# One ring of three PSUM pairs, the shift ahead of the splits, and rows normalised by ScalarE

## The edit

The two single banks and the two pairs become one ring of three pairs, and all fills pass through it in TensorE's program order. A half of a unit's scores fills one pair, and VectorE reduces it with one instruction. An expert's two products lie in one pair, read by ScalarE and VectorE. The last self group moves from before the loop into steps -3 to 0, and the context groups 0 and 1 into steps 1 to 6. GpSimd makes the shift ahead of adding and splitting, with stores and loads mostly one step later in the tables. The rows of the second and third layernorm are normalised by ScalarE in mid-step, with two more small GpSimd instructions for the bias; the statistics of the third are taken one step earlier. Store 1 goes to ScalarE's queue and load 1 to SyncE's.

```diff
 MID = {
-    -3: (("context_x", 0),),
-    -2: (("context_k", 0), ("context_x", 1)),
-    -1: (("context_v", 0), ("context_k", 1)),
-    0: (("context_v", 1),),
-    1: (("offset", 0),),
-    2: (("context_x", 2),),
-    7: (("xh", CROSS, 0),),
+    -3: (("self_x", 3),),
+    -2: (("self_k", 3),),
+    -1: (("self_q", 3),),
+    0: (("self_v", 3),),
+    1: (("context_x", 0),),
+    2: (("context_k", 0),),
+    3: (("context_v", 0),),
+    4: (("context_x", 1),),
+    5: (("context_k", 1),),
+    6: (("context_v", 1),),
+    7: (("xh", CROSS, 0), ("offset", 0)),
     8: (("cross_x", 0),),
     9: (("cross_q", 0),),
...
 LATE = {
...
-    9: (("split_a", 9),),
-    10: (("split_b", 9), ("store", 9), ("moments", CROSS, 1)),
-    11: (("root", CROSS, 1), ("load", 9), ("split_a", 10)),
-    12: (("split_b", 10), ("store", 10)),
-    13: (("load", 10), ("split_a", 11)),
+    9: (("load", 8), ("split_a", 9)),
+    10: (("split_b", 9), ("moments", CROSS, 1)),
+    11: (("root", CROSS, 1), ("store", 9), ("split_a", 10)),
+    12: (("load", 9), ("split_b", 10)),
+    13: (("store", 10), ("split_a", 11)),
...
-BEFORE = [(k, g) for g in range(NG) for k in ("self_x", "self_k", "self_q", "self_v")]
+PLACES = 3
+BEFORE = [(k, g) for g in range(NG - 1) for k in ("self_x", "self_k", "self_q", "self_v")]
...
-        ps_single = [stack.enter_context(nc.psum_tensor(f"ps_single{n}", [128, 512], F32)) for n in range(2)]
-        ps_pair = [stack.enter_context(nc.psum_tensor(f"ps_pair{n}", [128, 2, 512], F32)) for n in range(2)]
+        ps_ring = [stack.enter_context(nc.psum_tensor(f"ps_ring{n}", [128, 2, 512], F32)) for n in range(PLACES)]
...
+            def place(*fill):
+
+                at = ring_at[fill]
+                if at >= PLACES:
+                    for reader in READERS[order[at - PLACES][0]]:
+                        read_by(pe, reader, at - PLACES)
+                return ps_ring[at % PLACES]
...
+                elif kind == "xh":
+                    k = NG * STAGE[more[0]] + g
+                    act.wait_ge(rstd_done, k + 1)
+                    written(act, ("self_x", "cross_x", "ffn_x")[(k - 2) // NG], (k - 2) % NG)
+                    for j in range(GB):
+                        b = GB * g + j
+                        last = nc.scalar.activation(xh[k % 2][:, j, :], hid[:, b, :], ACT.Identity, scale=rstd[:, b:b + 1],
+                                                    bias=lean[:, b:b + 1])
+                    last.then_inc(xh_done, 1)
...
-            def maxima(u, half, a):
-
-                ps = single("scores", u, half, a)
-                if half == 0 and a == 0:
+            def maxima(u, half):
+
+                ps = place("scores", u, half)
+                if half == 0:
                     need(dve, shift_done, u - 1)
-                nc.vector.tensor_reduce(smax[u % 2][:, a, GB * half:GB * half + GB], ps[:, :].rearrange("n (p m) -> n p m", p=GB),
-                                        AX.X, ALU.max).then_inc(single_free["dve"], 1)
+                nc.vector.tensor_reduce(smax[u % 2][:, :, GB * half:GB * half + GB], ps[:, :, :].rearrange("n a (p m) -> n a p m", p=GB),
+                                        AX.X, ALU.max).then_inc(ring_free["dve"], 1)
...
                 for work in LATE.get(t, ()):
-                    if work[0] != "expert":
+                    if work[0] == "root":
                         extra(*work)
...
-                for work in MID.get(t, ()) + LATE.get(t, ()):
-                    if work[0] == "expert":
+                for work in LATE.get(t, ()):
+                    if work[0] != "root":
                         extra(*work)
```

More of the change, by code:

```diff
@@ L98 @@
[L98 to L107, removed]
+    -1: (("split_b", 5),),
+    0: (("store", 5), ("add", 6)),
+    1: (("load", 5), ("split_a", 6)),
@@ new lines @@
+    2: (("split_b", 6),),
+    3: (("store", 6), ("add", 7)),
+    4: (("load", 6), ("split_a", 7)),
+    5: (("split_b", 7),),
+    6: (("store", 7), ("split_a", 8), ("moments", CROSS, 0)),
+    7: (("root", CROSS, 0), ("load", 7), ("split_b", 8)),
+    8: (("store", 8),),
+    9: (("load", 8), ("split_a", 9)),
[3 more added lines that the diff above has]
+    13: (("store", 10), ("split_a", 11)),
@@ new lines @@
+    14: (("load", 10), ("split_b", 11), ("moments", CROSS, 2)),
+    15: (("root", CROSS, 2), ("store", 11), ("split_a", 12)),
+    16: (("load", 11), ("split_b", 12)),
+    17: (("store", 12), ("split_a", 13)),
+    18: (("load", 12), ("split_b", 13), ("moments", CROSS, 3)),
+    19: (("root", CROSS, 3), ("store", 13), ("split_a", 14)),
+    20: (("load", 13), ("split_b", 14)),
+    21: (("store", 14), ("split_a", 15)),
+    22: (("load", 14), ("split_b", 15), ("moments", FFN, 0)),
+    23: (("root", FFN, 0), ("store", 15)),
@@ L108 @@
+    24: (("load", 15),),
+    26: (("moments", FFN, 1),),
+    27: (("root", FFN, 1),),
+    28: (("logits", 1),),
+    29: (("route_max", 0), ("route_first", 0)),
+    30: (("route_second", 0), ("route_gates", 0), ("moments", FFN, 2), ("expert", 0)),
+    31: (("root", FFN, 2), ("expert", 1)),
+    32: (("ffn_x", 2), ("expert", 2)),
     33: (("logits", 2), ("expert", 3)),
-    34: (("expert", 5),),
-    35: (("moments", FFN, 3), ("root", FFN, 3), ("expert", 6), ("xh", FFN, 3)),
-    36: (("ffn_x", 3), ("expert", 7)),
@@ L112 @@
-    37: (("logits", 3), ("route_max", 1)),
+    34: (("moments", FFN, 3), ("expert", 4)),
+    35: (("root", FFN, 3), ("xh", FFN, 3), ("expert", 5)),
+    36: (("ffn_x", 3), ("expert", 6)),
+    37: (("logits", 3), ("expert", 7), ("route_max", 1)),
     38: (("route_first", 1),),
@@ L116, with ring_order @@
 FIRST, LAST = -AHEAD, 32 + B - 1
-SINGLES = {"self_x": "act", "self_v": "act", "expert": "dve"}
-PAIRS = {"self_k": "dve", "self_q": "dve", "cross_x": "act", "cross_q": "act", "context_x": "act", "context_k": "act",
-         "context_v": "act", "offset": "act", "ffn_x": "act", "logits": "act", "expert": "act"}
-BEFORE = [(k, g) for g in range(NG) for k in ("self_x", "self_k", "self_q", "self_v")]
+READERS = {"self_x": ("act",), "self_v": ("act",), "self_k": ("dve",), "self_q": ("dve",), "cross_x": ("act",), "cross_q": ("act",),
+           "context_x": ("act",), "context_k": ("act",), "context_v": ("act",), "offset": ("act",), "ffn_x": ("act",),
+           "logits": ("act",), "expert": ("act", "dve"), "scores": ("dve",), "shifted": ("act",)}
+PLACES = 3
+BEFORE = [(k, g) for g in range(NG - 1) for k in ("self_x", "self_k", "self_q", "self_v")]
 XT_USES = [w for w in BEFORE if w[0] == "self_x"] + [
-    w for t in range(FIRST, LAST + 1) for table in (MID, LATE) for w in table.get(t, ()) if w[0] in ("cross_x", "context_x")]
+    w for t in range(FIRST, LAST + 1) for table in (MID, LATE) for w in table.get(t, ()) if w[0] in ("self_x", "cross_x", "context_x")]
 XT_LAST = {"self_x": "self_v", "cross_x": "cross_q", "context_x": "context_v"}
[L129 to L145, removed]
+def ring_order():
+    fills = list(BEFORE)
     for t in range(FIRST, LAST + 1):
@@ L148, in ring_places @@
             if 0 <= t + AHEAD < U:
-                for a in range(2):
-                    fill(single, single_reader, ("scores", t + AHEAD, half, a), "dve")
+                fills.append(("scores", t + AHEAD, half))
             if half == 1:
-                for work in MID.get(t, ()):
-                    extra(work)
+                fills += [w for w in MID.get(t, ()) if w[0] in READERS]
             if 0 <= t < U:
[L155 to L158, removed]
+                fills.append(("shifted", t, half))
+        fills += [w for w in LATE.get(t, ()) if w[0] in READERS]
+    return fills
 def build(nc, x, ctx_in, wq1, wk1, wv1, wq2, bq2, wk2, bk2, wv2, bv2, wo2, bo2, router, experts,
@@ L310, in full_of, with read_by, read, written @@
             return context_full[g % 2] if kind == "context_k" else full[(n if n < 2 * NG else g) % 2]
[L312 to L334, removed]
+        def read_by(eng, reader, at):
+            eng.wait_ge(ring_free[reader], sum(reader in READERS[fill[0]] for fill in order[:at + 1]))
+        def read(eng, *fill):
+            for reader in READERS[fill[0]]:
+                read_by(eng, reader, ring_at[fill])
+        def written(eng, *fill):
+            eng.wait_ge(ring_full, ring_at[fill] + 1)
         def store(eng, n):
@@ L352, in load @@
             if use >= RING:
-                eng.wait_ge(pair_full, pair_at["shifted", GB * (use - RING) + GB - 1, 1] + 1)
+                written(eng, "shifted", GB * (use - RING) + GB - 1, 1)
             for a in range(2):
@@ L394, in extra @@
                     load(sp, n)
+            store(sp, 0)
             for n in (0, 1):
-                store(sp, n)
-            load(sp, 0)
+                load(sp, n)
             for n in (2, 3):
@@ L454, in xt_of @@
             def xt_of(kind, g):
-                read_x(pe, kind, g)
+                read(pe, kind, g)
                 return xts[XT_USES.index((kind, g)) % 2]
@@ L483, in extra @@
```

(122 more changed lines are left out.)

164 lines of the change are left out of this document (60 added, 104 removed).

## The computation

```python
def _layernorm(x, eps=1e-05):
    m = jnp.mean(x, axis=-1, keepdims=True)
    v = jnp.var(x, axis=-1, keepdims=True)
    return (x - m) / jnp.sqrt(v + eps)

def attention(q, k, v):                       # 16 heads, D = 8; self: q, k rotated, no bias
    attn = softmax(einsum('bhnd,bhmd->bhnm', q, k) * 8 ** -0.5)
    return einsum('bhnm,bhmd->bhnd', attn, v)

def experts(x, router_w, expert_weights):     # E = 8, K_TOP = 2
    probs = softmax(x @ router_w.T)
    vals, idx = top_k(probs, 2)
    weights = vals / (vals.sum(-1) + 1e-06)
    return sum over the two: (x @ expert_weights[idx] + probs[idx]) * weights

x = x + self_attention(_layernorm(x))
x = x + cross_attention(_layernorm(x), ctx_1024)
x = x + experts(_layernorm(x))
```

## Where the time went without the edit

| what | value |
|---|---|
| median of 3 runs (lowest to highest) | 281.12 us (278.13 to 284.37) |
| profiled execution, its own time | 282.52 us |
| its span | 280.5 us |
| mean granted TensorE clock, share of full speed | 0.872 |
| busy: PE, DVE, ACT, POOL | 205.8, 183.3, 127.3, 132.6 us |
| first and last reduction of scores start at | 51.4 and 212.2 us |
| chain of waits by engine | PE 35%, DVE 27%, issue 14%, POOL 11%, DMA 6%, ACT 3% |

### Profiler output for the unedited kernel

One profiled execution on the slowest core, in us unless ns is written; L12 is line 12 of the kernel. 1 busy time (PEld: TensorE's weight loads), 2 busy tenths in 40 slices (PEclk: granted clock), 3 DMA queues, 4 the chain that ended last, 5 costly groups with the idle time before them and its releaser, 6 DMA issues.

```text
span 280.5 us, 6893 instructions
## 1 busy us (share of the span) xinstructions
PE 205.8 (73%) x2490; PEld 130.2 (46%) x2490; DVE 183.3 (65%) x490; ACT 127.3 (45%) x257; POOL 132.6 (47%) x275
## 2 busy tenths in 40 slices
PE   1884759478887758787777769986979679666692
PEld 1542433345655536355444546654757445233240
DVE  2698151644368996577698595786585588746763
ACT  1140110223656644465565654663566725602363
POOL 4316762142456751754674863641242135822476
PEclk9999595955769986799999995998899999959599
DMA  6537999603631878057575684572000000000011
GB/s 191 132 104 251 199 350 240 154 9 113 116 115 28 207 157 182 9 152 188 116 190 156 138 198 123 117 188 45 4 1 6 2 4 19 20 19 19 0 39 37
DMA packets 24342, 30.42 MB, mean 108 GB/s; under 512 B 3213, under 2 KB 22262, under 8 KB 22774
## 3 DMA queue, kind: packets, MB, share of 16 engines
q1 hardware_dynamic: 23654, 28.95, 41.2%
q10 hardware_dynamic: 656, 1.05, 1.8%
HBM read 16.00 MB, written 13.63 MB: 106 GB/s over the span
## 4 chain that ended last, share of the span: by engine, by line
PE 35%; DVE 27%; issue 14%; POOL 11%; DMA 6%; ACT 3%; SPq 1%; ACTq 0%; POOLq 0%; DVEq 0%
DVE smax L921 14%; PE ps_single L546 6%; DVE xh L882 6%; PE ps_pair L498 6%; PE ps_x L578 5%; PE ps_single L529 3%; PE ps_pair L531 3%; DMA qst<-scratch 2%; DMA scratch<-part 2%; PE ps_pair L510 2%; PE ps_pair L445 2%; PE ps_pair L462 2%; POOL two L1075 2%; POOL rest L1054 2%; PE ps_pair L562 2%
## 5 line engine op out<-in xcount | busy, mean ns | idle before, releaser
L921 DVE TENSOR_REDUCE smax<-ps_single 128x4 f32<-128x512 f32 x128 | 82.3, 684 | 32.9 <-PE ps_single L546 31.8
L740 ACT ACTIVATE probs<-ps_pair 128x1024 f32<-128x1024 f32 x64 | 65.4, 1024 | 28.0 <-PE ps_pair L562 27.4
L546 PE MATMUL ps_single<-kst,qst 48*128 48x128 bf16 x512 | 28.7, 237 | 30.2 <-DVE smax L921 26.8
L578 PE MATMUL ps_x<-probs,vpad 128*32 128x128 f32 x1024 | 38.1, 294 | 1.6 <-ACT att_t L756 1.6
L546 PEld LDWEIGHTS ps_single<-kst,qst 48*128 48x128 bf16 x512 | 17.6, 101 | 44.9 <-DVE smax L921 34.7
L1111 POOL CAST shift<-smax 128x16 bf16<-128x16 f32 x32 | 6.3, 196 | 55.7 <-DVE smax L921 55.5
L578 PEld LDWEIGHTS ps_x<-probs,vpad 128*32 128x32 f32 x1024 | 28.6, 117 | 6.4 <-ACT probs L740 1.9
L562 PE MATMUL ps_pair<-qst,kst 50*128 50x128 bf16 x512 | 27.6, 230 | 0.0
L498 PE MATMUL ps_pair<-xt,wt 128*128 128x512 f32 x32 | 20.9, 806 | 4.4 <-ACT xt L672 4.4
L882 DVE TENSOR_SCALAR xh<-hid,moments,rstd 128x128 f32<-128x128 f32 x48 | 22.1, 521 | 3.1 <-POOL rstd L1019 3.1
L529 PE MATMUL ps_single<-experts_s,vself 128*128 128x512 f32 x32 | 18.8, 673 | 5.1 <-DVE acc L910 5.1
(11 more groups left out here) (120 smaller groups left out, 342.7 us busy)
## 6 DMA issues: line engine op xcount, KB each, us to landing
scratch<-part SPq DMA_DIRECT2D x16, 384.0 KB, 3.0
kst<-scratch SPq DMA_DIRECT2D x16, 384.0 KB, 5.9
qst<-scratch SPq DMA_DIRECT2D x14, 384.0 KB, 6.2
scratch<-part SPq DMA_DIRECT2D x16, 256.0 KB, 3.2
scratch<-part SPq DMA_DIRECT2D x16, 128.0 KB, 2.8
qst<-shift_t SPq DMA_DIRECT2D x64, 4.0 KB
out<-hid SPq DMA_DIRECT2D x8, 128.0 KB, 1.8
hid<-in_x SPq DMA_DIRECT2D x1, 768.0 KB, 6.0
```

What stands on the lines that cost most here:

```text
L546: ins = pe.matmul(ps_single[(at + a) % 2][:, N * p:N * p + N], qst[rows, ring, GB * half + p, cols], kst[rows, ring, GB * half + p, cols], ...
L578: last = pe.matmul(ps_x[32 * j:32 * j + 32, N * a:N * a + N], vpad[u % 2][:, 4 * a + j, 32 * s:32 * s + 32], probs[u % 2][:, j // 2, a, (2 ...
L740: nc.scalar.activation(probs[u % 2][:, half, :, :, :].rearrange("m a p n -> m (a p n)"), ps[:, :, :].rearrange("m k n -> m (k n)"), ACT.Ex ...
L921: nc.vector.tensor_reduce(smax[u % 2][:, a, GB * half:GB * half + GB], ps[:, :].rearrange("n (p m) -> n p m", p=GB), AX.X, ALU.max).then_i ...
```

## Forecast, written ahead of the run

The prediction took TensorE and VectorE alternating in the attention loop, plus GpSimd's waits before splits, as the bound. Prologue 6, shift 12, reductions and rows 6, ring 3 off, late loads 8 on: 281 - 6 - 12 - 6 - 3 + 8 = 262 us, between 251 and 273.

## Timing with the edit

Slower: a run takes 12.9% more time than it did.

The changed kernel takes 314.88 us (median of 4 runs, 314.03 to 318.52) against 282.62 us of the kernel before in the same comparison: a ratio of 1.129 with a 95% interval of 1.110 to 1.147, slower. The ratio is not that of the two medians, since it counts only executions within 1.5% of the fastest of their kernel: two of four of the kernel before (278.13 and 281.12 us) and all four of the changed one. The span of the profiled execution is 312.2 us, the mean granted TensorE clock 0.811 (before: 280.5 us and 0.872).

What follows compares the result with a forecast made beforehand.

Steps and rivals of the forecast that it cites:

- 2 us of stall in each of four groups, 8 us: Cross groups: the last tile's load, asked for just ahead of its first scores, stalls 2 us per group, adding 8 us.
- The shift ahead of splitting frees 12 us: Attention loop, GpSimd: making the ready shift before the split frees about 3 us in each of four groups, 12 us.
- The holes of 3.8 us: Attention loop: GpSimd stands still before a split until ScalarE writes the cross query, holes of 3.81 and 3.42 us.
- the 5.5 us I wrote: Attention loop before the change: steps said to last about 5.5 us from 102 to 213 us.
- 12 us for prologue, reductions and rows together: Stretch ahead of the loop and VectorE's loop work: 6 us net from the prologue, 6 us from reductions and rows.
- where I had estimated 8: VectorE in the attention loop: fewer, wider reductions save an estimated 64 times 0.12 us, 8 us.
- The ring shortens the expert tail by 3 us: Expert tail behind the loop: the three-deep ring makes it 3 us shorter.
- The rows on ScalarE were counted as a gain: Layernorm rows: 32 pieces of 521 ns leave VectorE, 17 us; with the reductions only 6 us counted.
- The rival that they caused the holes: Cross groups: ScalarE's rows make ScalarE wait for GpSimd in step 12 and hold TensorE; no chance given.
- The adverse case I named: Late loads stall TensorE 5 to 6 us per group and ScalarE sets the step: 279 us; within 2% got 0.12.

## Review

### Why the prediction was wrong

The forecast was 262 us, faster, with 0.05 for slower; the kernel took 314.88 us against 282.62 us. The main cause is that the query stacks of the cross groups (the split queries that TensorE forms scores from, stored to DRAM and loaded back) reach TensorE too late, and that is shown. Putting only the stores and loads back to their earlier steps took the time to 292.51 us; putting GpSimd's splits ahead of the shift as well took it to 281.45 us, the time of the kernel before (281.81 us beside it). Of the 33.4 us between the changed kernel and that run, the table of stores and loads is 22.4 us and GpSimd's order 11.1 us; taken in the other order 26.8 and 6.6 us. Between their lowest times (314.03 and 275.92 us) it is 38.1 us: 24.6 and 13.5, or 31.0 and 7.1. The second loss is the tail behind the loop, 16.8 us longer in the trace; its cause is open.

- **"2 us of stall in each of four groups, 8 us" was the term that failed.** The mechanism was right: a load takes 6 us to land and is asked for in the step ahead of its reader. Its size was not. TensorE idled 4.6, 4.1, 6.2 and 4.5 us ahead of the first scores of the four groups (the holes), 19.3 us in all, and the 16 steps of these groups lost 30.9 us. The load goes out behind the shift's rows of the same step on SyncE's queue (rows at 117.35 us, load at 118.73 us), and those come late when the step is held; in the first of these steps TensorE had waited 2.06 us for ScalarE before. Around the holes it ran at the lower of its two levels, 1.2 GHz: the weighing matmuls of one unit took 1.94 us on both sides of the hole at 121.25 us and 1.08 us in the steps before; the granted clock was 0.68 and 0.57 of full speed in 120 to 160 us, where it had been 1.00 in the kernel before. The steps around the first two holes took 13.0 and 6.8, then 12.4 and 6.8 us, and most of the others near 4. How the 11.6 us beyond the holes divide between clock and held steps was not separated. The Trainium skill (TensorE: Matmul & The Clock Gate, section "HAM oscillation — how this bites in real kernels") describes such a loop: waits for transfers drop the clock, and the work behind each of them starts slow. This trace agrees at the third hole (granted clock 1.00 in 170 to 175 us, 0.50 in 181 to 186 us), while at the first the clock had fallen before the hole, behind the wait for ScalarE.
- **"The shift ahead of splitting frees 12 us" had the wrong sign.** It cost 6.6 to 11.1 us at the medians. The split that GpSimd made in front of the shift is the head of a longer chain: split, store, load, scores. With the shift ahead, the second half of the split waited for the next step's maxima: with the table put back, the store of the first cross query stack went out at 111.41 us with the shift ahead and at 105.68 us with the splits ahead, its load at 116.84 and 112.11 us. The holes of 3.8 us that I read from the chain of waits before were real, but the scores that needed the load came later through them too, which gave it time; that reading is argued and was not tested. The steps there lasted 5.2 us in the mean (103.16 to 207.99 us for 20), not quite the 5.5 us I wrote.
- **The trace before warned in one group of four, and I did not read it.** In the first group the load was just in time: it went out at 124.22 us and its reader started at 130.93 us, without a wait. In the last, TensorE waited 2.30 us for it (at 193.10 us). I saw that the load would move by a step and priced it as what exceeds a step, and not from the times at which it was issued and read, which the trace had.
- **The ring, the wide reductions and the shorter prologue together won a little more than counted,** but no run took one of them away by itself. I had counted 12 us for prologue, reductions and rows together; by step 12 the changed kernel was 13.9 us ahead, 9.9 us of it before the first scores. With stores, loads and splits as before that lead still stood at step 25 (13.2 us) and had not grown, so over the cross groups the change as a whole won nothing more. The wide reductions saved 4.6 us of VectorE's busy time (82.3 to 77.7 us) where I had estimated 8.
- **"The ring shortens the expert tail by 3 us" was wrong.** The tail up to the second routing grew by 16.8 us. In the changed kernel ScalarE waits 4.59 us for the gates of expert 0 in step 30, and 3.50 us for the third layernorm's roots in step 31, both in front of exponentials of unit 31, whose scores TensorE had written by 243.96 and 244.77 us. The Trainium skill (PSUM — Partial Sum Buffer, section "Engine vs sequencer instructions") says that ScalarE's queue is strictly first in, first out; the timeline agrees, as the exponentials start at 246.85 us, as soon as the expert's products have run. What these waits cost is not shown: moving the experts alone changed nothing clear of the noise (313.97 us), as the roots then held ScalarE for 4.37 us at the same place; putting the whole tail back to its steps, on the kernel with stores, loads and splits as before, took 277.15 us against 281.45 us at the medians, but 276.98 against 275.92 us at the lowest times. Some 11 us of the tail are open in any case (72.2 us from step 25 to the second routing, 61.3 us in the kernel before): the shared ring, the place of the experts in a step and the clock were not separated.
- **The rows on ScalarE were counted as a gain and cost 8.4 us:** with them back on VectorE the changed kernel took 306.49 us, and 7.8 us of that show at the second routing, hardly any in the loop. The rival that they caused the holes fell with this run: TensorE's scores still waited 21.0 us.
- **The adverse case I named** (late loads of 5 to 6 us in each group, 279 us) had the right cause, but I priced it without what comes on top of the holes and beside gains that were not there.

### What to carry to other kernels

Before a transfer is moved by a step, read from the trace when it is issued, how long it takes to land and when its reader starts; a load that is just in time has no slack, and a trace may show no wait for it (here it showed one in one of four groups). Work that seems to block a small operation may be the head of a longer chain, so follow both to their readers before swapping them. On an engine that runs in order, look for work that waits for another engine in front of work that is ready; where two such waits hang on the same source, removing one says nothing on the other. Where executions of a kernel spread over 9 us, a difference of 4 us between medians is no gain.

### What the runs showed of the hardware

- One reduction of 128x1024 took 1218 ns against 684 ns for 128x512. Back to back the small ones overlap in the profile: 128 of them kept VectorE busy 82.3 us, and 64 of the wide ones 77.7 us, a saving of 72 ns a pair, where I had estimated 120 ns.
- A row piece of 128x128 took 481 ns on ScalarE and 521 ns on VectorE in their means; moving 32 of them to ScalarE cost 8.4 us of the kernel's time.
- A wait of TensorE of 2.06 us (for ScalarE, up to 115.26 us) lay ahead of a fall of the granted clock from 1.00 (113 to 115 us) to 0.50 (from 117 us on), with the weighing matmuls of a unit at 1.94 us; the lower clock then held through the hole of 4.58 us and into the next step, up to 131 us.
